# Cross attention on eight cores: the query maxima from 64 rows each, two heads side by side in the array, and one pool of PSUM banks

## The chip, the cores and the metric

The kernel runs on one Trainium2 chip, on 8 cores, each with its own engines: TensorE for matmuls (PE in the profile, its weight loads PEld), VectorE (DVE), ScalarE (ACT), GpSimd (POOL) and SyncE (SP), which issues DMAs. The cores don't exchange data. The metric is device microseconds of the slowest core; lower is better. Before the change the median of three runs is 548.96 us (548.79 to 550.58).

## The reference

A transformer block on 2048 tokens of width 256, in float32. `_ln` is a layer norm with gain and shift; a second attention looks at 1601 context tokens of width 192.

```python
def _attn(xq, xc, Wq, Wk, Wv, Wo, bo):          # 16 heads of 64
    q = (xq @ Wq).reshape(B, N, HEADS, D_HEAD)
    k = (xc @ Wk).reshape(B, S, HEADS, D_HEAD)
    v = (xc @ Wv).reshape(B, S, HEADS, D_HEAD)
    scores = jnp.einsum('bnhd,bshd->bhns', q, k) * D_HEAD ** -0.5
    attn = jax.nn.softmax(scores, axis=-1)
    return jnp.einsum('bhns,bshd->bnhd', attn, v).reshape(B, N, 1024) @ Wo + bo

x = _attn(_ln(x, g1, b1), _ln(x, g1, b1), Wq1, Wk1, Wv1, Wo1, bo1) + x
x = _attn(_ln(x, g2, b2), context, Wq2, Wk2, Wv2, Wo2, bo2) + x
x = _geglu_ff(_ln(x, g3, b3), Wp, bp, Wf, bf) + x   # a * gelu(gate) @ Wf
```

## The kernel before

Each core owns 256 queries and computes all keys and values for itself. The work is cut into 16 units: a unit is one pair of heads of one attention. Units 0 to 7 are the self-attention (2048 keys, 16 tiles of 128 keys), units 8 to 15 the cross attention (1601 keys, 13 tiles). Numbers are held in two parts, a high part rounded to fp32r and a low part, the difference; products of high and low parts are added where full precision is needed.

Per tile of a unit TensorE computes the scores of 128 keys against the 256 queries of both heads (`scores`, L835 and L841: two pairs of matmuls of 256 columns into one PSUM bank), ScalarE exponentiates them (L1067), GpSimd adds them into a running sum (L808), and TensorE multiplies them with the values (`weighted_values`, L855). L855 already uses the array in two halves: the weights of a head are 64 columns wide, head 0 goes to output partitions 0 to 63 and head 1 to 64 to 127. The row sums of a unit (`sum`, L962) are cut the same way. All other matmuls use the full width of the array.

While the tiles of unit u run, the keys, queries, values and maxima of unit u+1 are made, as "jobs" that are written by hand into lists: `PLACES` holds, for each unit and tile, what TensorE issues behind the scores of that tile (`k0` to `k3`: a chunk of keys, 512 wide in the self-attention, 400 to 402 in the cross attention; `q`; `v`; `m0` to `m7`: the maxima; `row`; `sum`; `y`; `pv`: the weighted values of the tiles so far). `BETWEEN` holds the jobs of three stretches without tiles: "start" (up to about 53 us), "change" (between the two attentions, about 300 to 328 us) and "end". VectorE and ScalarE go through the same jobs in the same order. Nothing is reordered at run time: each engine takes its list in order and waits on semaphores.

The softmax needs an upper estimate of each query's maximum over all keys. A job `m` (`max_pair`, L861) takes one key chunk and one tile of 128 queries, and issues two matmuls, one for each head. `k_both` of a head holds the high part of the keys in 64 rows and the low part in the other 64, and `q_hi` holds the high part of the queries twice, so a matmul over 128 rows gives high queries times (high + low) keys. VectorE reduces each of the two results to one column of `part_max` (L1231, in `job_part`, L1220); after the last job of a unit it reduces these to `query_max` (L1235), which TensorE transposes (`row`, L948), ScalarE negates, and a DMA places as a 65th row of the low query part, so that the second score matmul (65 rows) subtracts the maximum. There are 8 jobs `m` for each of 16 units, 128 in all, 256 matmuls.

PSUM has 8 banks: 2 for scores, 3 for the maxima (used in turn, L870), 1 for the weighted values, 2 for the other jobs ("work"). `Counts` (L418) gives each job of `WORK` the least recently used of the 2 work banks inside the units, and of 4 (work and score banks) in the stretches between. TensorE waits before a job until the last user of its bank has been read out (`taken`).

Of the kernel before, what the change touches and what calls it, by code (L numbers as in the profile page):

```python
# [7 lines left out]
ALU = mybir.AluOpType  # L8
ACT = mybir.ActivationFunctionType
AX = mybir.AxisListType  # L10

P = 128
HALF = P // 2
# [9 lines left out]
Q_TILES = QUERIES // P  # L23
# [16 lines left out]
K_CHUNKS = 4  # L40
# [60 lines left out]
def max_job(T, n):  # L101

    return ("max", T, n // Q_TILES, n % Q_TILES)
# [19 lines left out]
WARM = (20, 8, 8, 6, 15, 14, 9)  # L123
# [287 lines left out]
    return steps + stretch("end", UNITS)  # L411


WORK = ("turn", "ctx", "k", "q", "v", "row", "sum", "y", "yt", "lt")
SPLIT = ("k", "q")


class Counts:  # L418


    def __init__(self, steps):
        self.number, self.bank, self.uses, self.split, self.max_number = {}, {}, {}, {}, {}
        self.turned, self.value_last = {}, {}
        used = [0] * 4
        between = True
        for step in steps:
            between = step.tile is None
            for job in step.jobs:
                if job[0] == "max":
                    self.max_number[job] = 2 * len(self.max_number)  # L430
                if job[0] in WORK:
                    n = self.number[job] = len(self.number)

                    banks = range(4) if between else range(2)
                    self.bank[job] = min(banks, key=lambda b: (self.last(b, n), b))
                    used[self.bank[job]] += 1
                    self.uses[job] = used[self.bank[job]]
                if job[0] in SPLIT:
                    self.split[job] = len(self.split)
                if job[0] == "v":  # L440
                    self.value_last[job[1]] = job

    def last(self, bank, n):
        return max((m for job, m in self.number.items() if m < n and self.bank.get(job) == bank), default=-1)

    def uses_before(self, bank, tile, steps):

        count = 0
        for step in steps:
            if step.tile == tile:  # L450
                return count
            count += sum(1 for job in step.jobs if self.bank.get(job) == bank)


STEPS = schedule()
COUNTS = Counts(STEPS)
# [41 lines left out]
def xattn_block(nc, x, ctx, cols, bias, wqk, wv, wo, wp, wf, out):  # L498
    number, bank_of, uses = COUNTS.number, COUNTS.bank, COUNTS.uses
# [3 lines left out]
    with stack:  # L503
# [3 lines left out]
        def sem(name):  # L507
            return stack.enter_context(nc.semaphore(name))
# [17 lines left out]
        q_hi = [[sb(f"q_hi{b}{a}", [P, QUERIES], FP32R) for a in range(2)] for b in range(2)]  # L526
# [28 lines left out]
        k_both, k_one = [], []  # L555
# [39 lines left out]
        def psum(name):  # L595
            return stack.enter_context(nc.psum_tensor(name, [P, BANK], FP32))

        score_banks = [psum(f"scores{n}") for n in range(2)]
        max_banks = [psum(f"max_scores{n}") for n in range(3)]
        out_bank = psum("attn_out")  # L600
        work_banks = [psum(f"work{n}") for n in range(2)] + score_banks
        ff_banks = max_banks + [out_bank]

        x_loaded = [sem(f"x_loaded{g}") for g in range(GROUPS)]
# [39 lines left out]
        max_ready = sem("max_ready")  # L644
        max_taken = sem("max_taken")
        query_max_ready = sem("query_max_ready")
        work_ready = sem("work_ready")
        work_taken = [sem(f"work_taken{n}") for n in range(4)]
# [163 lines left out]
        def _(pe):  # L812
# [45 lines left out]
                                            start=(t == 0), stop=(t == LAYERS[layer].steps - 1))  # L858
                last.then_inc(values_used, 1)

            def max_pair(job):  # L861
                _, T, j, i = job
                start, width = LAYERS[layer_of(T)].max_chunks[j]
                if j == 0 and i == 0:
                    pe.wait_ge(hi_ready, COUNTS.split["q", T] + 1)
                if i == 0:
                    pe.wait_ge(taken(("k", T, j)), uses["k", T, j])
                for a in range(2):
                    n = COUNTS.max_number[job] + a
                    if n >= 3:  # L870
                        pe.wait_ge(max_taken, n - 2)
                    nc.tensor.matmul(max_banks[n % 3][:, 0:width], q_hi[T % 2][a][:, i * P:(i + 1) * P],  # L872
                                     k_both[T % 2][a][:, start:start + width],
                                     start=True, stop=True).then_inc(max_ready, 1)

            def keep_clock(transposes):


                for _ in range(transposes):
                    nc.tensor.transpose(max_banks[0][:, 0:P], ident[:, :], ident[:, :])  # L880

            def work_job(job, unit_tiles):
                kind, work = job[0], work_of(job)

                if uses[job] > 1:
                    pe.wait_ge(taken(job), uses[job] - 1)
                if bank_of[job] >= 2 and unit_tiles > 0:
# [101 lines left out]
            for step in STEPS:  # L989
                if step.tile is not None:  # L990
                    scores(*step.tile)
                    tiles += 1
                for job in step.jobs:
                    if job[0] == "max":
                        max_pair(job)
                    elif job[0] == "warm":
                        keep_clock(WARM[job[1]])
# [12 lines left out]


            keep_clock(20)
# [180 lines left out]
        def _(dve):  # L1193
# [26 lines left out]
            def job_part(job):  # L1220
                kind = job[0]
                if kind == "max":
# [233 lines left out]
```

## Time and profile before

| | us |
|---|---|
| median of 3 runs | 548.96 |
| the profiled execution | 549.34 |
| its span, first to last instruction, slowest core | 547.3 |
| spans of the 8 cores | 545.1 to 547.3 |
| TensorE busy with matmuls (PE) | 531.3 (97%) |
| VectorE busy | 373.0 (68%) |
| ScalarE busy | 306.6 (56%) |
| GpSimd busy | 291.3 (53%) |

"Busy" is the time in which an engine has at least one instruction under way. Matmuls overlap (one starts before the one ahead has ended), so what a matmul takes of TensorE's time is read from start to start in the timeline, not from its duration. A profile row gives line, engine, operation, output and inputs; 128*64 behind a matmul means 128 rows and 64 columns of the array. The "releaser" is what ended an idle time; "issue" means that the profile shows nothing that was waited for. The granted TensorE clock is 1.0 in all 40 slices of the span.

### The profile page before, as it was taken

What the parts mean: (1) busy time and instruction counts of PE and PEld (TensorE: products, weight loads), DVE (VectorE), ACT (ScalarE), POOL (GpSimd) and SP (SyncE); (2) the same over time, 40 slices, a digit from 0 to 9 for tenths busy, and PEclk for the clock granted to TensorE, in tenths of its full rate; (3) what the DMA queues carried; (4) which work ended last, traced back from release to release, by engine and by line L of the source; (5) the groups of instructions that cost most, each with busy time, mean ns of one, the idle gap of its engine ahead of it and who ended that gap; (6) DMA issues with size and microseconds to landing.
All of it is one profiled execution on the core that took longest, in us unless ns stands there. A gap on an engine that the chain in (4) does not pass through costs nothing.

```text
span 547.3 us, 9872 instructions; the slowest of 8 cores (545.1 to 547.3 us)
## 1 busy us (share of the span) xinstructions
PE 531.3 (97%) x3650; PEld 430.6 (79%) x3650; DVE 373.0 (68%) x658; ACT 306.6 (56%) x596; POOL 291.3 (53%) x228
## 2 busy tenths in 40 slices
PE   4899999999999999999999999999999999999997
PEld 4799877778778787787777987787878878776797
DVE  4784657767477674766944476579767676788874
ACT  4955546564554645546464647565555647566641
POOL 5330674747447374474867003856656565767700
PEclk9999999999999999999999999999999999999999
DMA  7640213031040220403112010321212144420000
GB/s 194 173 98 22 68 30 89 9 82 47 10 98 1 69 56 12 97 2 83 43 41 51 4 46 20 81 60 45 66 26 65 27 141 129 117 60 11 1 2 20
DMA packets 22558, 31.43 MB, mean 57 GB/s; under 512 B 3437, under 2 KB 15982, under 8 KB 22510
## 3 DMA queue, kind: packets, MB, share of 16 engines
q1 hardware_dynamic: 22510, 30.79, 22.1%
q8 instruction: 30, 0.49, 0.4%
q14 instruction: 18, 0.15, 0.1%
HBM read 15.53 MB, written 0.26 MB: 29 GB/s over the span
## 4 chain that ended last, share of the span: by engine, by line
PE 87%; DVE 7%; ACT 2%; DMA 1%; issue 1%; POOL 0%; SPq 0%; DVEq 0%; ACTq 0%
PE attn_out L855 19%; PE work L918 13%; PE scores L835 11%; PE work L932 11%; PE max_scores L872 9%; PE scores L841 9%; DVE part_max L1231 3%; PE scores L932 3%; PE work L970 2%; PE work L944 2%; PE max_scores L1041 2%; DMA v_sb<-x 1%; PE work L962 1%; PE scores L1022 1%; DVE k_both L1298 1%
## 5 line engine op out<-in xcount | busy, mean ns | idle before, releaser
L808 POOL TENSOR_TENSOR sums<-sums,probs 128x512 f32<-128x512 f32 (+1 forms) x194 | 252.4, 1301 | 100.4 <-ACT probs L1067 91.2
L1067 ACT ACTIVATE probs<-scores 128x512 f32<-128x512 f32 (+1 forms) x232 | 133.4, 598 | 91.8 <-PE scores L841 74.1
L1231 DVE TENSOR_REDUCE part_max<-max_scores 128x1 f32<-128x512 f32 (+2 forms) x256 | 147.0, 626 | 27.3 <-PE max_scores L872 25.1
L835 PE MATMUL scores<-q_hi,k_both 128*128 128x256 f32 (+1 forms) x464 | 129.0, 302 | 0.4 <-ACT probs L1067 0.4
L841 PE MATMUL scores<-q_lo,k_one 65*128 65x256 f32 (+1 forms) x464 | 120.2, 283 | 0.0
L1298 DVE TENSOR_TENSOR k_both<-work,k_both 64x512 fp32r<-64x512 f32 (+2 forms) x128 | 80.8, 631 | 55.4 <-ACT k_both L1140 54.0
L835 PEld LDWEIGHTS scores<-q_hi,k_both 128*128 128x128 f32 (+1 forms) x464 | 87.0, 188 | 24.3 <-issue 18.9
L855 PE MATMUL attn_out<-probs,v_sb 128*64 128x256 f32 x824 | 103.9, 386 | 0.0
L841 PEld LDWEIGHTS scores<-q_lo,k_one 65*128 65x128 f32 (+1 forms) x464 | 87.3, 188 | 2.3
L1140 ACT CAST k_both<-work 64x512 fp32r<-64x512 f32 (+2 forms) x128 | 68.4, 534 | 36.3 <-PE work L918 35.0
L855 PEld LDWEIGHTS attn_out<-probs,v_sb 128*64 128x64 f32 x824 | 53.7, 136 | 34.2 <-issue 7.8
L872 PE MATMUL max_scores<-k_both,q_hi 128*128 128x512 f32 (+2 forms) x256 | 79.1, 387 | 0.7 <-DVE part_max L1231 0.4
L808 POOL TENSOR_TENSOR sums<-probs 128x512 f32<-128x512 f32 x16 | 20.6, 1287 | 109.5 <-ACT probs L1067 105.8
L872 PEld LDWEIGHTS max_scores<-k_both,q_hi 128*128 128x128 f32 x256 | 42.3, 189 | 9.9 <-DVE part_max L1231 4.2
L1152 ACT COPY v_sb<-work 128x512 f32<-128x512 f32 (+1 forms) x41 | 23.3, 572 | 41.1 <-PE work L932 40.9
L932 PE MATMUL work<-w_v_parts,xn_hi 128*128 128x256 f32 x208 | 38.7, 288 | 0.0
L932 PEld LDWEIGHTS work<-w_v_parts,xn_hi 128*128 128x128 f32 x208 | 31.4, 189 | 3.4 <-issue 1.9
L1298 DVE TENSOR_TENSOR q_lo<-work,q_hi 64x256 fp32r<-64x256 f32 x28 | 11.8, 421 | 26.0 <-ACT q_hi L1145 25.8
L1303 DVE RECIPROCAL sum_recip<-work 128x256 f32<-128x256 f32 x14 | 24.5, 1752 | 3.6 <-PE work L962 3.6
L1333 DVE TENSOR_TENSOR x_own<-x_own,work 128x512 f32<-128x512 f32 x14 | 9.6, 686 | 21.7 <-PE work L970 21.7
L918 PE MATMUL work<-xn_hi,w_k_hi 128*128 128x512 f32 x64 | 21.7, 420 | 1.1 <-POOL xn_lo L792 1.1
L1145 ACT CAST q_hi<-work 64x256 fp32r<-64x256 f32 x56 | 20.6, 367 | 2.5 <-PE work L944 1.8
(161 smaller groups left out, 728.0 us busy)
## 6 DMA issues: line engine op xcount, KB each, us to landing
k_one<-k_both SPq DMA_DIRECT2D x64, 128.0 KB, 2.3
k_one<-k_both SPq DMA_DIRECT2D x48, 100.0 KB, 2.2
v_sb<-x SPq DMA_DIRECT2D x4, 512.0 KB, 8.1
w_v<-wv SPq DMA_DIRECT2D x8, 256.0 KB, 2.7
w_q<-wqk SPq DMA_DIRECT2D x16, 128.0 KB, 2.3
w_k_raw<-wqk SPq DMA_DIRECT2D x16, 128.0 KB, 2.4
w_o<-wo SPq DMA_DIRECT2D x16, 128.0 KB, 2.3
v_sb<-wp SPq DMA_DIRECT2D x4, 512.0 KB, 4.7
```

The lines of the kernel that those rows point to most:

```text
L808: nc.gpsimd.tensor_tensor(acc, probs[0:rows, (g - 1) % RING, :] if t == 1 else acc, probs[0:rows, g % RING, :], ALU.add).then_inc(sums_add ...
L835: nc.tensor.matmul(dst, k_both[b][a][:, cut], q_hi[b][a][:, :], start=True, stop=False)
L841: last = nc.tensor.matmul(dst, k_one[b][a][:, cut], q_lo[b][:, a, :], start=False, stop=True)
L855: last = nc.tensor.matmul(out_bank[a * HALF:(a + 1) * HALF, 0:QUERIES], values_of(Q)[0:m, t, col:col + HALF], probs[0:m, g % RING, a * QUE ...
L872: nc.tensor.matmul(max_banks[n % 3][:, 0:width], q_hi[T % 2][a][:, i * P:(i + 1) * P], k_both[T % 2][a][:, start:start + width], start=Tru ...
L918: last = nc.tensor.matmul(work[:, 0:width], (w_k_hi, w_k_lo)[part // 2][0:rows, part % 2, :], src[0:rows, start:start + width], start=(n = ...
L932: last = nc.tensor.matmul(work[0:m, (t % 2) * QUARTER:(t % 2 + 1) * QUARTER], src[0:rows, t * P:t * P + m], w_v_parts[Q % 2][0:rows, part, :],
L1067: nc.scalar.activation(probs[0:m, g % RING, :], score_banks[g % 2][0:m, :], ACT.Exp, scale=SCALE).then_inc(probs_ready, 1)
L1140: last = nc.scalar.copy(k_both[T % 2][a][rows, start:start + width], work[rows, 0:width])
L1231: nc.vector.tensor_reduce(part_max[:, a * Q_TILES + i, j:j + 1], max_banks[n % 3][:, 0:width], AX.X, ALU.max).then_inc(max_taken, 1)
L1298: last = nc.vector.tensor_tensor(lo, work_of(job)[rows, 0:width], hi.bitcast(FP32), ALU.subtract)
L1303: nc.vector.reciprocal(sum_recip[:, :], work_of(job)[:, 0:QUERIES]).then_inc(taken(job), 1)
```

## The change

The maxima are computed from the high parts alone: head 0 multiplies rows 0 to 63 of its `q_hi` and `k_both`, head 1 rows 64 to 127, so the two matmuls of a job `m` lie in two halves of the array's rows and are issued one behind the other into two different banks. The three banks of the maxima join the pool of the other jobs: inside the units all jobs and each half of an `m` share 5 banks (work 0 and 1, and the former maxima banks), between the units 7 (with the score banks, 4 in the stretch at the end), each time the least recently used. The semaphores of the maxima (`max_ready`, `max_taken`) are replaced by those of the pool, one count per bank; ahead of the reduction to `query_max` VectorE waits for the counts of all 16 partial maxima in place of one count. The lists `PLACES` and `BETWEEN` stay as they are, the order of instructions on each engine too.

```diff
 class Counts:
     def __init__(self, steps):
...
+        used, last = [0] * 7, [-1] * 7
+        final = max(k for k, step in enumerate(steps) if step.tile is not None)
+        for k, step in enumerate(steps):
+            if step.tile is not None:
+                banks = (0, 1, 4, 5, 6)
+            else:
+                banks = range(4) if k > final else range(7)
             for job in step.jobs:
-                if job[0] == "max":
-                    self.max_number[job] = 2 * len(self.max_number)
-                if job[0] in WORK:
-                    n = self.number[job] = len(self.number)
-
-                    banks = range(4) if between else range(2)
-                    self.bank[job] = min(banks, key=lambda b: (self.last(b, n), b))
-                    used[self.bank[job]] += 1
-                    self.uses[job] = used[self.bank[job]]
+                for part in parts_of(job):
+                    if part[0] in WORK:
+                        n = self.number[part] = len(self.number)
+
+                        bank = self.bank[part] = min(banks, key=lambda b: (last[b], b))
+                        last[bank] = n
+                        used[bank] += 1
+                        self.uses[part] = used[bank]
...
-        work_banks = [psum(f"work{n}") for n in range(2)] + score_banks
+        work_banks = [psum(f"work{n}") for n in range(2)] + score_banks + max_banks
...
-            def max_pair(job):
+            def max_pair(job, unit_tiles):
...
                 for a in range(2):
-                    n = COUNTS.max_number[job] + a
-                    if n >= 3:
-                        pe.wait_ge(max_taken, n - 2)
-                    nc.tensor.matmul(max_banks[n % 3][:, 0:width], q_hi[T % 2][a][:, i * P:(i + 1) * P],
-                                     k_both[T % 2][a][:, start:start + width],
-                                     start=True, stop=True).then_inc(max_ready, 1)
+                    part, rows = job + (a,), slice(a * HALF, (a + 1) * HALF)
+                    if uses[part] > 1:
+                        pe.wait_ge(taken(part), uses[part] - 1)
+                    if bank_of[part] in (2, 3) and unit_tiles > 0:
+                        pe.wait_ge(probs_ready, unit_tiles)
+                    nc.tensor.matmul(work_of(part)[:, 0:width], q_hi[T % 2][a][rows, i * P:(i + 1) * P],
+                                     k_both[T % 2][a][rows, start:start + width],
+                                     start=True, stop=True).then_inc(work_ready, 1)
...
                     for a in range(2):
-                        n = COUNTS.max_number[job] + a
-                        dve.wait_ge(max_ready, n + 1)
-                        nc.vector.tensor_reduce(part_max[:, a * Q_TILES + i, j:j + 1], max_banks[n % 3][:, 0:width], AX.X,
-                                                ALU.max).then_inc(max_taken, 1)
+                        part = job + (a,)
+                        dve.wait_ge(work_ready, number[part] + 1)
+                        nc.vector.tensor_reduce(part_max[:, a * Q_TILES + i, j:j + 1], work_of(part)[:, 0:width], AX.X,
+                                                ALU.max).then_inc(taken(part), 1)
                     if (j, i) == (K_CHUNKS - 1, Q_TILES - 1):
-                        dve.wait_ge(max_taken, n + 1)
+                        for earlier in [max_job(T, n) + (a,) for n in range(Q_TILES * K_CHUNKS) for a in range(2)]:
+                            dve.wait_ge(taken(earlier), uses[earlier])
                         nc.vector.tensor_reduce(query_max[:, :], part_max[:, :, :], AX.X,
                                                 ALU.max).then_inc(query_max_ready, 1)
```

## Rows read from the trace of the kernel before

**Rows 1.** The page: busy share of two engines; the chain that ended last.

```profile
PE 531.3 (97%) x3650; PEld 430.6 (79%) x3650; DVE 373.0 (68%) x658; ACT 306.6 (56%) x596; POOL 291.3 (53%) x228
PE 87%; DVE 7%; ACT 2%; DMA 1%; issue 1%; POOL 0%; SPq 0%; DVEq 0%; ACTq 0%
```

**Rows 2.** Busy time by stretch: window, length, PE, PEld, DVE, ACT, POOL, clock, DMA.

```profile
53.00:300.00 247.00, 245.60 (x1668) 193.12 (x1668) 166.00 (x250) 135.45 (x258) 150.90 (x117) 1.00 0.20 49
328.00:516.00 188.00, 186.16 (x1281) 147.10 (x1282) 137.56 (x235) 113.75 (x227) 121.58 (x93) 1.00 0.24 62
```

**Rows 3.** Timeline, PE: start, length, what; a job of 512 columns in unit 3.

```profile
158.31 0.29 PE L841 MATMUL scores<-q_lo,k_one 65*128 65x256 f32 x1
158.43 0.64 PE L872 MATMUL max_scores<-k_both,q_hi 128*128 128x512 f32 x2
158.90 0.28 PE L835 MATMUL scores<-q_hi,k_both 128*128 128x256 f32 x1
```

**Rows 4.** Timeline, PE: a job of 400 columns in unit 10.

```profile
387.10 0.53 PE L872 MATMUL max_scores<-k_both,q_hi 128*128 128x400 f32 x2
387.47 0.28 PE L835 MATMUL scores<-q_hi,k_both 128*128 128x256 f32 x1
```

**Rows 5.** Timeline, PE: from full width to column halves, behind 256, 512, 400 columns.

```profile
159.27 0.28 PE L841 MATMUL scores<-q_lo,k_one 65*128 65x256 f32 x1
159.47 0.87 PE L855 MATMUL attn_out<-probs,v_sb 128*64 128x256 f32 x6
...
154.15 0.40 PE L918 MATMUL work<-xn_hi,w_k_lo 128*128 128x512 f32 x1
154.47 0.44 PE L855 MATMUL attn_out<-probs,v_sb 128*64 128x256 f32 x2
...
390.07 0.53 PE L872 MATMUL max_scores<-k_both,q_hi 128*128 128x400 f32 x2
390.52 0.44 PE L855 MATMUL attn_out<-probs,v_sb 128*64 128x256 f32 x2
```

**Rows 6.** Timeline, PE: from the last pair of column halves back to full width.

```profile
155.17 0.39 PE L855 MATMUL attn_out<-probs,v_sb 128*64 128x256 f32 x2
155.49 0.39 PE L835 MATMUL scores<-q_hi,k_both 128*128 128x256 f32 x1
155.71 0.28 PE L841 MATMUL scores<-q_lo,k_one 65*128 65x256 f32 x1
```

**Rows 7.** Timeline, PEld, the same place: idle time and its releaser in brackets.

```profile
154.47 0.63 PEld L855 LDWEIGHTS attn_out<-probs,v_sb 128*64 128x64 f32 x8 [0.37 <-issue]
155.49 0.19 PEld L835 LDWEIGHTS scores<-q_hi,k_both 128*128 128x128 f32 x1 [0.39 <-issue]
```

**Rows 8.** Waits: who waited for whom, us in total, times, longest.

```profile
PEld max_scores L872 <- DVE part_max L1231: 4.2, 18, 0.7
PEld scores L835 <- ACT probs L1067: 3.5, 10, 0.4
PE work L948 <- DVE query_max L1235: 1.3, 3, 0.6
PEld work L932 <- DVE k_both L1298: 1.1, 1, 1.1
```

**Rows 9.** Timeline, all engines, two places where a bank is used again.

```profile
27.12 1.39 DVE L1298 TENSOR_TENSOR k_both<-work,k_both 64x512 fp32r<-64x512 f32 x2
27.71 0.30 PEld L932 LDWEIGHTS scores<-w_v_parts,xn_hi 128*128 128x128 f32 x2
...
366.53 2.02 DVE L1231 TENSOR_REDUCE part_max<-max_scores 128x1 f32<-128x400 f32 x4 [0.61 <-PE max_scores L872]
367.82 0.19 PEld L872 LDWEIGHTS max_scores<-k_both,q_hi 128*128 128x128 f32 x1
```

**Rows 10.** Timeline, DVE: the end of the maxima of one unit.

```profile
136.58 1.28 DVE L1231 TENSOR_REDUCE part_max<-max_scores 128x1 f32<-128x512 f32 x2
137.90 0.17 DVE L1235 TENSOR_REDUCE query_max<-part_max 128x4 f32<-128x16 f32 x1
```

More of the change, by code:

```diff
@@ L411, in schedule, with parts_of @@
     return steps + stretch("end", UNITS)
-WORK = ("turn", "ctx", "k", "q", "v", "row", "sum", "y", "yt", "lt")
+WORK = ("max", "turn", "ctx", "k", "q", "v", "row", "sum", "y", "yt", "lt")
 SPLIT = ("k", "q")
+def parts_of(job):
+    return [job + (a,) for a in range(2)] if job[0] == "max" else [job]
 class Counts:
     def __init__(self, steps):
[L422 to L427, printed above, removed]
-            for job in step.jobs:
-                if job[0] == "max":
-                    self.max_number[job] = 2 * len(self.max_number)
-                if job[0] in WORK:
-                    n = self.number[job] = len(self.number)
-                    banks = range(4) if between else range(2)
-                    self.bank[job] = min(banks, key=lambda b: (self.last(b, n), b))
-                    used[self.bank[job]] += 1
-                    self.uses[job] = used[self.bank[job]]
+        self.number, self.bank, self.uses, self.split = {}, {}, {}, {}
+        self.value_last = {}
+        used, last = [0] * 7, [-1] * 7
[5 more added lines that the diff above has]
+                banks = range(4) if k > final else range(7)
+            for job in step.jobs:
+                for part in parts_of(job):
[5 more added lines that the diff above has]
+                        self.uses[part] = used[bank]
                 if job[0] in SPLIT:
@@ L441, in __init__ @@
                     self.value_last[job[1]] = job
-    def last(self, bank, n):
-        return max((m for job, m in self.number.items() if m < n and self.bank.get(job) == bank), default=-1)
     def uses_before(self, bank, tile, steps):
@@ L451, in uses_before @@
                 return count
-            count += sum(1 for job in step.jobs if self.bank.get(job) == bank)
+            count += sum(1 for job in step.jobs for part in parts_of(job) if self.bank.get(part) == bank)
 STEPS = schedule()
@@ L643, in xattn_block @@
         sums_added = sem("sums_added")
-        max_ready = sem("max_ready")
-        max_taken = sem("max_taken")
         query_max_ready = sem("query_max_ready")
         work_ready = sem("work_ready")
-        work_taken = [sem(f"work_taken{n}") for n in range(4)]
+        work_taken = [sem(f"work_taken{n}") for n in range(7)]
         hi_ready = sem("hi_ready")
@@ L868, in max_pair, with keep_clock @@
                 for a in range(2):
-                    n = COUNTS.max_number[job] + a
-                    if n >= 3:
-                        pe.wait_ge(max_taken, n - 2)
-                    nc.tensor.matmul(max_banks[n % 3][:, 0:width], q_hi[T % 2][a][:, i * P:(i + 1) * P],
-                                     k_both[T % 2][a][:, start:start + width],
-                                     start=True, stop=True).then_inc(max_ready, 1)
-            def keep_clock(transposes):
+                    part, rows = job + (a,), slice(a * HALF, (a + 1) * HALF)
[6 more added lines that the diff above has]
+                                     start=True, stop=True).then_inc(work_ready, 1)
+            def keep_clock(transposes, bank):
                 for _ in range(transposes):
-                    nc.tensor.transpose(max_banks[0][:, 0:P], ident[:, :], ident[:, :])
+                    nc.tensor.transpose(bank[:, 0:P], ident[:, :], ident[:, :])
             def work_job(job, unit_tiles):
@@ L886, in work_job @@
                     pe.wait_ge(taken(job), uses[job] - 1)
-                if bank_of[job] >= 2 and unit_tiles > 0:
+                if bank_of[job] in (2, 3) and unit_tiles > 0:
                     pe.wait_ge(probs_ready, unit_tiles)
@@ L994, in _ @@
                     if job[0] == "max":
-                        max_pair(job)
+                        max_pair(job, tiles)
                     elif job[0] == "warm":
-                        keep_clock(WARM[job[1]])
+                        keep_clock(WARM[job[1]], out_bank if tiles == 0 else max_banks[0])
                     elif job[0] in WORK:
@@ L1009, in _ @@
                     behind.append(step.tile)
-            keep_clock(20)
+            keep_clock(20, max_banks[0])
             pe.wait_ge(ff_weights_ready, FF_PIECES)
```

## The prediction

> **What bounds the kernel now.** I read the page first, then busy time by stretch, then TensorE's timeline from start to start, then the waits. TensorE is busy 97% of the span and holds 87% of the chain that ended last, VectorE 7% [rows 1]; in the long stretches of units it is busy 245.6 of 247 us and 186.2 of 188, VectorE 166 and 138 [rows 2]. So what TensorE's queue takes or saves in the units arrives at the end almost whole. Two things in its timeline matter here. First, at full width matmuls follow each other with no seam: a maximum of 512 columns starts 0.12 us behind the last score matmul, and the two take 0.47 us until the next score matmul starts [rows 3], so one costs 0.235; of 400 columns the two take 0.37, one 0.184 [rows 4]. Second, the array is already used in halves, by the weighted values, and this shows both sides of it: two matmuls start within 0.01 us of each other (the rows say x2 from one start) and run side by side, but each change between full width and halves leaves a gap [rows 5, 6], and the loader stands still 0.37 to 0.39 us with no releaser but "issue" [rows 7].
>
> **The price of a change of mode.** Into halves: behind a score matmul of 256 columns the next start comes 0.20 to 0.21 us on (159.27 to 159.47) where 0.12 is usual; behind 512 columns 0.32 (154.15 to 154.47) where 0.235 is usual; behind 400 columns 0.27 (390.25, the second of the two from 390.07, to 390.52) where 0.184 is usual [rows 5]. So some 0.09 us pass while the last matmul runs out. Then the first load is not hidden: the first matmul back at full width, with 128 columns of weights, lasts 0.39 us against 0.28 for the next [rows 6], 0.10 more, and the one behind it starts later by as much (0.22 behind it, not 0.12).
>
> The Trainium skill, "TensorEngine Tiling (Array Packing)", Key Properties, says that changing the mode, as against the tile, drains TensorE. By that rule halves of rows cost what halves of columns cost here; the trace agrees for columns, and no run here shows rows. Without it the sum below would be that of the first rival.
>
> **The change part by part.** (a) The pair in two row halves. Counted over the written lists, 128 jobs m stand in 124 places (three places hold two or three in a row). 108 places have full-width work on both sides, 9 follow weighted values, 4 stand ahead of them, 3 are the runs. Today there are 168 changes of mode; with row halves 403.
>
> A plain place of 512 columns costs 0.12 + 2 x 0.235 = 0.59 us now. After: 0.21 into the mode, 0.10 for the open load, 0.32 from the start of the pair to the next start, and 0.10 for the open load there, 0.73: +0.14. One of 400: 0.12 + 0.37 = 0.49 now; 0.21 + 0.10 + 0.27 + 0.10 = 0.68 after, +0.19. There are 63 of the first (8 of unit 0, 55 of units 1 to 7) and 45 of the second (for units 9 to 15): 8.8 + 8.6 = 17.4 us. Next to weighted values one change is paid already, and only 0.32 + 0.10 (or 0.27 + 0.10) stand against two strides: 1 place of 512 gains 0.05, 12 of 400 come out even. In the runs each further job pays one stride for two: -0.18 for the run of three (0.19 - 2 x 0.184), nothing for the runs of two. Sum +17.2 us. This assumes that a pair takes one stride (the columns' halves do) and that both loads run side by side. Bounds: with nothing paid at the borders, -26.8 (64 x 0.235 + 64 x 0.184, the second matmul of every pair); with the two matmuls one behind the other and the borders paid, 17.2 + 26.8 = +44.0. I take +17.2, by the rows nearest in kind.
>
> (b) The pool of banks. It removes waits of maxima for their third-last predecessor: 4.2 us of loader time, and 1.1 us of a value job for the keys ahead of it [rows 8]. Part of the loader's 4.2 lies beside a running matmul; between 0 and -5.3 I take half, -2.7. It can also add waits, as a maximum now stands behind keys or values. I set each job's start against the read-out of the last user of its new bank: in "start" the second value job would take the bank of the second key chunk, free at 28.51 where it is wanted at 27.71, 0.8 us late, and "change" has one more like it; in the units none is late, and the narrowest is the sixth job m in unit 9's list, which is wanted at 367.82, where the bank is free after two of the four reductions from 366.53, at some 367.55 [rows 9]. Between 0 and +2.1 I take +1.
>
> (c) VectorE's wait for 16 counts in place of one, ahead of L1235. Today L1235 starts 0.04 us behind the last reduction [rows 10]. Behind it wait `query_max`, the transpose on TensorE, the negation and the DMA of the row. The counts but the last are long reached, and the two reductions ahead last 1.28 us, which covers looking at them; without that cover, at the 0.04 us that the one wait takes today, 15 more are 0.6 us a unit, and they reach TensorE only where it waits at L948 already (3 times, 1.3 us [rows 8]). Between 0 and +1.8 I take 0. The queues of SP and GpSimd get nothing new.
>
> (d) Where TensorE becomes slower, its waits for others shrink: 3.5 us for ScalarE's exponentials, 1.3 for `query_max` [rows 8]. Between 0 and -4.8 I take -2, since the added time stands at the maxima and not where these waits are.
>
> (e) The multiplication itself drops the low parts of the keys; the columns streamed stay the same, and with them the reductions of 0.64 us.
>
> Sum against the profiled execution: 549.34 + 17.2 - 2.7 + 1 - 2 = 562.8; that execution is 0.4 above the median of the runs, so 562.4.
>
> **The rivals.** First, a change to row halves costs nothing: then every pair takes one stride, -26.8, -2.7 and +1 give 520.8, and TensorE, faster by 5%, would wait more for ScalarE and VectorE: today's 4.8 us of such waits at most half again, so about 523. The point that decides is the price of both borders of a place together: at 0.235 us (0.184 for 400 columns), the one stride that the pair saves, nothing is left; below that the change gains. For it: VectorE and ScalarE have room [rows 2]. Against: the trace has two modes, and every change between them shows the gap in both directions, also behind a long matmul [rows 5 to 7].
>
> The Trainium skill, "TensorEngine Tiling (Array Packing)", Theoretical Speedup, gives up to 2x for 64 rows. By that alone the outcome is this rival; the borders decide, since each place holds one pair.
>
> Second, the borders are paid and the halves don't run together. If only the loads follow each other, 0.10 x 124 = +12.4: 575. If the matmuls do, +26.8: 589. For it: nothing here shows row halves in fp32r, both read the same column side and write all 128 partitions of two banks. Against: column halves of loads and matmuls both start together [rows 5].
>
> The Trainium skill, "TensorE: Matmul & The Clock Gate", Part 3, states 3.07x measured for four row tiles. An estimate from it: a pair takes 1.3 strides, 0.3 x 26.8 = +8, 570.5.
>
> Third, nothing comes of the halves: full-width behaviour, two strides, no border. Then only the banks are left, 547.5 to 549. For it: 65 rows cost as much as 128 [rows 3]. Against: 128*64 does run in halves.
>
> **How the numbers follow.** My forecast 0.70, the first rival 0.16, the second 0.10, the third 0.04. The forecast's own range is 551 to 575: a load hidden at entry takes 0.10 x 115 (the places entered from full width) off, and 0.10 a place more adds as much. The range reaches on to the second rival's 589; what is left out is the first rival and the third, 0.20. A run of this kernel tells about 0.3% from no change. Faster than that: the first rival and a little of the third, 0.17; within: 0.03; slower: the rest, 0.80.
>
> **What would show it.** In the trace after: the two maxima of a job start within 0.01 us of each other; behind a score matmul of 256 columns they start 0.21 later, and the next score matmul starts 0.32 to 0.33 behind a pair of 512 and lasts 0.39. The loader's idle time put down to "issue" in front of maxima and of what follows them comes with nearly every job m, before it and behind it. If instead the pair starts 0.12 behind the scores and the next start comes 0.235 on, the first rival holds. Starts 0.24 apart in a pair show the second. Waits of maxima for L1231 should be gone, and TensorE's wait for `query_max` no larger. The forecast fails on a time under 551 or on borders much under 0.09 + 0.10 us.

## The result and the profile after

The changed kernel takes 567.93 us (median of four runs, 566.76 to 568.5), the kernel before 549.3 on the same chip: slower, ratio 1.0328 [1.0314, 1.0342], some 18 us. Forecast were 562.4 us and a range of 551 to 589. Some executions of any of these kernels are several per cent longer, with one die or both at a lower granted clock; they are left out of the medians and ratios below. The profiled execution took 566.76 us, 17.4 more than that of before. The page after, where it answers to [rows 1], and two of its costliest groups (busy us, mean ns of one, idle us before it, releaser):

```profile
PE 547.0 (97%) x3650; PEld 414.4 (73%) x3650; DVE 376.3 (67%) x658; ACT 306.3 (54%) x596; POOL 289.8 (51%) x228
...
PE 90%; DVE 5%; ACT 2%; issue 1%; DMA 1%; POOL 0%; DVEq 0%
...
L837 PE MATMUL scores<-q_hi,k_both 128*128 128x256 f32 (+1 forms) x464 | 136.6, 318 | 0.4 <-ACT probs L1071 0.4
...
L837 PEld LDWEIGHTS scores<-q_hi,k_both 128*128 128x128 f32 (+1 forms) x464 | 87.2, 188 | 37.9 <-issue 33.1
```

TensorE's busy time grew by 15.7 us although each pair now streams its columns at once. The loader stood still for 33.1 us with no releaser but "issue" ahead of the first score matmul alone, in 115 places, where it was 18.9 us in 49 before. That is the sign of a change of mode, as in [rows 7].

Two places show the price, one of 512 columns in unit 3 and one of 400 and 402 in unit 14 (timeline of TensorE after: start, length, what; to be read from start to start beside [rows 3, 4]):

```profile
159.94 0.28 PE L843 MATMUL scores<-q_lo,k_one 65*128 65x256 f32 x1
160.15 0.49 PE L876 MATMUL max_scores<-k_both,q_hi 64*128 64x512 f32 x2
160.58 0.73 PE L922 MATMUL work<-xn_hi,w_k_hi 128*128 128x512 f32 x2
161.15 0.63 PE L922 MATMUL work<-xn_lo,w_k_hi 128*128 128x512 f32 x2
...
508.97 0.28 PE L843 MATMUL scores<-q_lo,k_one 65*128 65x256 f32 x1
509.19 0.44 PE L876 MATMUL work<-k_both,q_hi 64*128 64x402 f32 x2
509.56 0.39 PE L837 MATMUL scores<-q_hi,k_both 128*128 128x256 f32 x1
509.78 0.29 PE L843 MATMUL scores<-q_lo,k_one 65*128 65x256 f32 x1
```

The two heads' matmuls start within 0.01 us of each other (x2 from one start), so the halves run together. In the first place the pair starts 0.21 behind the scores and the next start comes 0.43 behind the pair: 0.10 of load that nothing hides, and 0.32 or 0.33 in which 512 columns stream and run out. The two starts from 160.58 then take 0.57, where the next two take 0.47: 0.10 more. From the last score start to 160.58 with that 0.10 added it is 0.74 us; full width took 0.59. In the second place it is 0.22, 0.37 and 0.10, 0.69; full width took 0.49.

The Trainium skill, "TensorEngine Tiling (Array Packing)", Key Properties, says that a change of mode drains TensorE. This trace agrees for halves of rows too: 0.21 us to the pair, where 0.12 is usual.

The waits after, which answer to [rows 8] (who waited for whom, us in total, times, longest):

```profile
PE max_scores L952 <- DVE query_max L1240: 1.9, 2, 1.2
...
PE work L952 <- DVE query_max L1240: 1.5, 2, 1.1
...
PEld scores L837 <- ACT probs L1071: 3.8, 11, 0.4
...
PEld work L876 <- DVE part_max L1235: 0.4, 1, 0.4
```

The maxima's wait for their own banks fell from 4.2 us to 0.4. But the two waits that were to shrink grew: `query_max` from 1.3 to 3.4, ScalarE's exponentials from 3.5 to 3.8.

Where the time went is best seen unit by unit. This table is worked out from the traces of core 0: us from the first score load of a unit to that of the next, units 2 to 5 and 10 to 13 as means. "Change" is the change of layers, which follows unit 7. The last four columns are experiments, told of below. In "halves only" two of core 0's numbers are not those of most cores: unit 7 and change takes 52.1 to 52.2 on the seven others, and unit 14 takes 26.6 on four of them.

| stretch | before | after | pool only | halves only | pool + lists | halves + pool + lists |
|---|---|---|---|---|---|---|
| unit 1 | 32.06 | 32.77 | 31.54 | 33.08 | 31.48 | 32.77 |
| units 2 to 5, each | 34.20 | 35.35 | 34.09 | 35.49 | 34.09 | 35.35 |
| unit 6 | 29.12 | 29.55 | 27.74 | 29.42 | 27.74 | 29.56 |
| unit 7 and change | 51.04 | 53.13 | 52.97 | 53.62 | 49.40 | 49.60 |
| unit 8 | 23.94 | 24.06 | 23.20 | 25.05 | 24.26 | 25.12 |
| units 10 to 13, each | 24.74 | 25.84 | 24.66 | 26.06 | 24.66 | 25.85 |
| unit 14 | 24.15 | 26.28 | 25.78 | 24.99 | 24.25 | 24.02 |

A unit of 512 columns has eight places: 8 x 0.14 is 1.12, and each of units 2 to 5 grew by 1.15. A unit of 400 has six plain ones: 6 x 0.19 is 1.14, and units 10 to 13 grew by 1.10. This is with the pool, which takes some 0.1 off a unit; from "pool only" to "after" units 2 to 5 grow by 1.26, so a place of 512 comes nearer to 0.16. What does not fit are unit 7 with the change of layers (+2.1) and unit 14 (+2.1), where the same prices for their places give 0.4 and 0.8.

**The change of layers.** TensorE's timeline after, core 4 (idle time and its releaser in brackets), then three lines of VectorE's:

```profile
331.97 0.39 PE L936 MATMUL scores<-w_v_parts,ctx_rest 128*128 128x256 f32 x2
333.47 0.27 PE L952 MATMUL work<-ident,query_max 128*4 128x128 f32 x1 [1.11 <-DVE query_max L1240]
334.35 0.39 PE L936 MATMUL work<-w_v_parts,ctx_hi 128*128 128x256 f32 x1 [0.61 <-ACT v_sb L1156]
334.57 0.28 PE L936 MATMUL work<-w_v_parts,ctx_lo 128*128 128x256 f32 x1
...
336.00 0.41 PE L936 MATMUL max_scores<-w_v_parts,ctx_lo 128*128 128x256 f32 x1
336.21 0.41 PE L936 MATMUL max_scores<-w_v_parts,ctx_hi 128*128 128x256 f32 x1
...
324.03 1.06 DVE L1235 TENSOR_REDUCE part_max<-work 128x1 f32<-128x400 f32 x2 [0.41 <-PE work L876]
...
332.45 0.57 DVE L1235 TENSOR_REDUCE part_max<-scores 128x1 f32<-128x402 f32 x1
333.15 0.17 DVE L1240 TENSOR_REDUCE query_max<-part_max 128x4 f32<-128x16 f32 x1
```

The transpose of the row waits 1.11 us for VectorE, whose 16 reductions run from 324.03 to 333.02, and the job behind it 0.61 for a bank that ScalarE reads late. Then the same matmuls take 0.41 us, not 0.28, and start 0.21 apart, not 0.12: the lower of the two clocks, 1.2 GHz, for some 3.4 us. It shows in the windows of this stretch (window, length, busy time of PE, PEld, DVE, ACT and POOL, granted clock, DMA share, GB/s), core 4 first, core 7 below:

```profile
312.00:345.00 33.00, 31.20 (x215) 27.76 (x214) 16.47 (x38) 19.72 (x41) 1.29 (x1) 0.95 0.08 21
...
312.00:345.00 33.00, 31.14 (x225) 27.35 (x225) 17.85 (x41) 20.50 (x44) 1.63 (x2) 1.00 0.08 21
```

Seven cores show 0.95. Core 7 waited as long (1.13 and 0.61) and kept its clock: there unit 7 and the change grew by 0.6 us, on the others by 1.5 to 2.1. The slow stretch reaches into unit 8 on some of them. With unit 8 added, the seven take 77.2 us, core 7 75.7, and before it was 75.0. So 1.5 us is the clock. Without it the stretch grew by 0.7, less than the 1.7 that the borders of its places would cost by the forecast's prices; so what does not fit here is the clock, and not the two waits by themselves.

**Unit 14.** VectorE and, in the last line, GpSimd after:

```profile
508.92 1.53 DVE L1235 TENSOR_REDUCE part_max<-max_scores 128x1 f32<-128x400 f32 x3
510.37 1.60 DVE L1267 TENSOR_TENSOR xn_lo<-v_sb,xn_hi 128x512 fp32r<-128x512 f32 x1
511.90 1.05 DVE L1235 TENSOR_REDUCE part_max<-work 128x1 f32<-128x402 f32 x2
513.08 0.17 DVE L1240 TENSOR_REDUCE query_max<-part_max 128x4 f32<-128x16 f32 x1
...
508.79 4.31 POOL L810 TENSOR_TENSOR sums<-sums,probs 128x512 f32<-128x512 f32 x3 [0.16 <-ACT probs L1071]
```

And the same place before, VectorE, then GpSimd:

```profile
494.38 0.68 DVE L1262 TENSOR_TENSOR xn_lo<-v_sb,xn_hi 128x512 fp32r<-128x512 f32 x1
494.98 1.04 DVE L1231 TENSOR_REDUCE part_max<-max_scores 128x1 f32<-128x402 f32 x2
496.06 0.17 DVE L1235 TENSOR_REDUCE query_max<-part_max 128x4 f32<-128x16 f32 x1
...
494.78 2.78 POOL L808 TENSOR_TENSOR sums<-sums,probs 128x512 f32<-128x512 f32 x2 [0.72 <-ACT probs L1067]
```

The feed-forward's subtraction took 0.68 us when it began in a pause of GpSimd, and takes 1.60 inside three sums in a row. It stands ahead of the last two reductions, so `query_max` is late by as much and TensorE waits 1.21 us for it; an idle time of 0.94 follows ahead of the matmuls that read `o_norm`; the profile puts it down to "issue", but they start 0.10 us behind the end of VectorE's `o_norm`.

The Trainium skill, "SBUF — State Buffer", section "SBUF: two separate sides", says that a VectorE operation with two SBUF inputs and a GpSimd operation that reads SBUF exclude each other for a whole instruction, whichever starts first. These rows agree: the added 0.92 us is less than one sum, 1.4. Whether the two meet is a matter of when TensorE gets there. On all eight cores the same subtraction takes 0.7 us before and in experiments 2 and 3, told of below, and TensorE doesn't wait for `query_max` in unit 14; in experiment 1 it takes 1.6 and TensorE waits 1.5.

### The profile page after: what moved, and what is told of

Same layout as the page of the kernel before. It is cut to its first block, busy times and chain, and to the rows that moved or that the text cites. A ratio compares the mean times of both kernels' runs of the same rounds, so it can differ in the third digit from the quotient of the medians.

```text
span 564.7 us, 10002 instructions; the slowest of 8 cores (563.7 to 564.7 us)
## 1 busy us (share of the span) xinstructions
PE 547.0 (97%) x3650; PEld 414.4 (73%) x3650; DVE 376.3 (67%) x658; ACT 306.3 (54%) x596; POOL 289.8 (51%) x228
## 4 chain that ended last, share of the span: by engine, by line
PE 90%; DVE 5%; ACT 2%; issue 1%; DMA 1%; POOL 0%; DVEq 0%
PE attn_out L857 19%; PE scores L837 13%; PE scores L843 9%; PE max_scores L922 9%; PE max_scores L936 6%; PE work L922 5%; PE max_scores L876 4%; PE work L936 4%; PE work L876 4%; DVE part_max L1235 3%; PE scores L936 2%; PE max_scores L948 2%; PE max_scores L1045 2%; PE max_scores L974 1%; PE max_scores L884 1%
## 5 line engine op out<-in xcount | busy, mean ns | idle before, releaser
L837 PEld LDWEIGHTS scores<-q_hi,k_both 128*128 128x128 f32 (+1 forms) x464 | 87.2, 188 | 37.9 <-issue 33.1
L1235 DVE TENSOR_REDUCE part_max<-max_scores 128x1 f32<-128x512 f32 (+2 forms) x145 | 86.7, 628 | 20.7 <-PE max_scores L876 15.1
L1303 DVE TENSOR_TENSOR k_both<-max_scores,k_both 64x512 fp32r<-64x512 f32 (+2 forms) x82 | 51.6, 629 | 41.2 <-ACT k_both L1144 40.3
L1235 DVE TENSOR_REDUCE part_max<-work 128x1 f32<-128x512 f32 (+2 forms) x105 | 63.2, 627 | 15.1 <-PE max_scores L876 7.7
L1144 ACT CAST k_both<-max_scores 64x512 fp32r<-64x512 f32 (+2 forms) x82 | 43.7, 533 | 23.4 <-PE max_scores L922 22.7
L876 PE MATMUL max_scores<-k_both,q_hi 64*128 64x512 f32 (+2 forms) x145 | 46.8, 465 | 0.0
L1303 DVE TENSOR_TENSOR k_both<-work,k_both 64x512 fp32r<-64x512 f32 (+2 forms) x44 | 27.8, 631 | 19.4 <-ACT k_both L1144 18.9
L876 PE MATMUL work<-k_both,q_hi 64*128 64x512 f32 (+2 forms) x105 | 37.7, 469 | 0.1
L1144 ACT CAST k_both<-work 64x512 fp32r<-64x512 f32 (+2 forms) x44 | 23.5, 534 | 13.3 <-PE work L922 12.9
L876 PEld LDWEIGHTS max_scores<-k_both,q_hi 64*128 64x128 f32 x145 | 18.5, 183 | 11.6 <-issue 4.1
L936 PE MATMUL max_scores<-w_v_parts,xn_hi 128*128 128x256 f32 x128 | 24.4, 294 | 0.0
```

The source lines that it names most:

```text
L837: nc.tensor.matmul(dst, k_both[b][a][:, cut], q_hi[b][a][:, :], start=True, stop=False)
L876: nc.tensor.matmul(work_of(part)[:, 0:width], q_hi[T % 2][a][rows, i * P:(i + 1) * P], k_both[T % 2][a][rows, start:start + width], start= ...
L936: last = nc.tensor.matmul(work[0:m, (t % 2) * QUARTER:(t % 2 + 1) * QUARTER], src[0:rows, t * P:t * P + m], w_v_parts[Q % 2][0:rows, part, :],
L1144: last = nc.scalar.copy(k_both[T % 2][a][rows, start:start + width], work[rows, 0:width])
L1303: last = nc.vector.tensor_tensor(lo, work_of(job)[rows, 0:width], hi.bitcast(FP32), ALU.subtract)
```

## The experiments

Times are medians, ratios against the kernel before on the same chip.

**1. The pool alone.** One pool of banks, but the maxima over all 128 rows, so without the multiplication by high parts alone:

```diff
-                    part, rows = job + (a,), slice(a * HALF, (a + 1) * HALF)
+                    part, rows = job + (a,), slice(0, P)
```

> Edit: the changed kernel, but each maximum is again a matmul over all 128 rows; only the pool of banks (and VectorE's wait for 16 counts) is left of the change. Theory (the borders of the halves make the change slow, the pool gives nothing because VectorE's reductions, not the banks, set the end of the places where maxima waited): 549 +- 1 us, no mode change at the maxima, waits of maxima for the reductions gone and TensorE's waits for query_max larger instead. Rival (the term of the prediction, 2.7 saved and 1 lost): 547.5. Rival (the pool itself costs the part of the 18.6 us that the borders don't explain): 550.5 or more.

550.0 us, ratio 1.0018 [1.0008, 1.0028], at the upper end of what was expected. The table shows that this near nothing is two things: units 1 to 6 and 8 to 13 are 3.5 us shorter, and unit 7 with the change, and unit 14, together 3.6 longer. Of the 3.6, 1.5 is the clock again: core 1 kept it in the change and takes 51.47 there, where core 0 takes 52.97. The waits of TensorE in this run:

```profile
PE max_scores L952 <- DVE query_max L1240: 2.3, 2, 1.5
PE work L952 <- DVE query_max L1240: 2.0, 2, 1.4
```

So the lateness of `query_max` needs no row halves. TensorE gets through the units sooner, arrives at VectorE's two tightest places earlier and waits there.

**2. The halves alone.** Three banks in turn as before, operands cut to row halves:

```diff
-                    nc.tensor.matmul(max_banks[n % 3][:, 0:width], q_hi[T % 2][a][:, i * P:(i + 1) * P],
-                                     k_both[T % 2][a][:, start:start + width],
+                    rows = slice(a * HALF, (a + 1) * HALF)
+                    nc.tensor.matmul(max_banks[n % 3][:, 0:width], q_hi[T % 2][a][rows, i * P:(i + 1) * P],
+                                     k_both[T % 2][a][rows, start:start + width],
```

> Edit: the kernel before, with its three banks for the maxima, but the two matmuls of a job over 64 rows each in the two halves. Theory (borders are the cost): +17.2 us by the sum over 124 places, so 566.5 +- 1.5; a pair starts within 0.01 us, 0.21 behind a score matmul, and the next start comes 0.42 behind a pair of 512. Rival (the halves in themselves are free and the pool's new waits cost): 523 to 530. Rival (the pool's credit was real and is now missing): 569 to 570.

568.92 us, ratio 1.0360 [1.0344, 1.0377]. Expected were 565 to 568, so it missed by 0.9. The whole loss comes with the row halves: +1.29 in each of units 2 to 5, 0.16 a place. Units 0 to 14 together grew by 17.1 us on the three cores that kept their clock, and by 18.5 to 18.8 on the five others. Those had 3.4 us at the lower clock too, core 0 in the change and four cores in unit 14; the slowest core of the profiled execution is one of them. With the halves the pool gives 1 us (by the ratios 1.8). Of TensorE's waits for `query_max` this is left:

```profile
PE work L949 <- DVE query_max L1236: 0.7, 2, 0.4
```

So here they shrank, from 1.3 us: their growth came with the pool.

**3. Both heads in the same rows.** The changed kernel with the second head's operands in rows 0 to 63 too, so that its maxima are those of other numbers:

```diff
-                    part, rows = job + (a,), slice(a * HALF, (a + 1) * HALF)
+                    part, rows = job + (a,), slice(0, HALF)
```

> Edit: the changed kernel, but the second head's maximum is taken from rows 0 to 63 as the first head's (there lie the low parts of its keys, so its shift of the softmax is another number). Both matmuls of a job use the same half of the rows, the mode changes stay. Theory (a pair in two halves runs side by side and saves one stride; the borders cost more): the saved stride goes, 64 x 0.235 + 64 x 0.184 = 26.8 us more than the changed kernel, 594 +- 3, starts in a pair 0.18 to 0.24 apart. Rival (the halves don't give anything, the time is that of two matmuls one after the other anyway): 568, as the changed kernel.

587.27 us, ratio 1.0694 [1.0675, 1.0713]. TensorE, a place of unit 3:

```profile
162.71 0.28 PE L843 MATMUL scores<-q_lo,k_one 65*128 65x256 f32 x1
162.92 0.72 PE L876 MATMUL work<-k_both,q_hi 64*128 64x512 f32 x2
163.56 0.74 PE L922 MATMUL max_scores<-xn_hi,w_k_hi 128*128 128x512 f32 x2
```

The mode stays, and with it both borders: 0.21 ahead of the pair as before. The pair lasts 0.72, not 0.49: one stride more, since one half works twice. Each of units 2 to 5 is 1.8 us longer than in the changed kernel (8 x 0.235 is 1.88). So the changed kernel does run the heads side by side, and with the borders paid either way that is worth 19.3 us (by the ratios 20.1). The expected 594 +- 3 was missed, too high by 6.7 us. Most of that lies in unit 7 with the change and unit 14: they were to grow by 1.5 us each and became 0.7 and 0.8 us shorter than in the changed kernel. All eight cores kept their clock in the change here, and unit 14's subtraction met a pause.

**4. The row one job later in the change of layers.** The changed kernel with one move in two lists, TensorE's and ScalarE's:

```diff
-        "... m.5 v.5.6 m.6 m.7 v.6.0 row v.6.1 v.6.2",
+        "... m.5 v.5.6 m.6 m.7 v.6.0 v.6.1 row v.6.2",
-        "table.1 v.5.3 v.5.4 v.5.5 row v.5.6 v.6.0 v.6.1 v.6.2",
+        "table.1 v.5.3 v.5.4 v.5.5 v.5.6 v.6.0 row v.6.1 v.6.2",
```

> Edit: the changed kernel; in the stretch between the two attentions the job row stands one value job later in TensorE's list and two value copies later in ScalarE's. Theory (there VectorE's 16 reductions bound the stretch: TensorE stands 1.1 us for query_max and 0.6 for a bank that ScalarE frees late, and behind this standstill the granted clock falls to half for 3.4 us on 7 of 8 cores, about 1.5 us more): all three go, 565 +- 0.8, clock 1.0 at 335 us on all cores. Rival (the wait moves to the scores of the next unit and the clock falls there): 567 to 568.

564.87 us, ratio 1.0286 [1.0267, 1.0304]: 3.1 us back, as expected. The granted clock is 1.00 on all eight cores in this stretch. A part of the wait only moved, as the rival had it: unit 8 takes 25.1 us, 1.05 more than in the changed kernel, since TensorE now stands at its first scores until the DMA has placed the row (core 0):

```profile
335.48 0.36 PE L843 MATMUL scores<-q_lo,k_one 65*128 65x256 f32 x1 [0.84 <-DMA q_lo<-max_rows]
```

**5. Two pieces of the feed-forward behind the row.** The changed kernel with unit 14's list changed:

```diff
-        "m5 m6 ff1",
+        "m5 m6",
-        "sum ff2 pv row wo",
-        "",
+        "sum pv row wo",
+        "ff1 ff2",
```

> Edit: the changed kernel; in unit 14 two splits of feed-forward weights (ff1, ff2), which stand between the maxima in VectorE's list, go behind the job row. Theory (unit 14 is 2.1 us longer than before where the borders explain 0.8, because such a split takes VectorE 1.60 us when it meets a sum of GpSimd's and 0.68 when it doesn't, and TensorE stands 1.21 us for query_max): unit 14 from 26.28 to some 25.0 us, the run 566.6 +- 0.6. Rival (VectorE is late there for the 16 counts or for the bank of a maximum, not for the split): unit 14 stays at 26.3, 567.9.

565.76 us, ratio 1.0304 [1.0286, 1.0321]: 2.2 back (by the ratios 1.3). Unit 14 falls to 24.0, under its length before and under the 25.0 expected; the time, 566.0 to 567.2 by the expectation, is just under that too. The change is that of the changed kernel, and here cores 1 and 3 kept their clock in it.

**6. Two jobs m in a run.** The changed kernel with lists in which two jobs of one chunk stand together, mostly behind weighted values, and unit 14's feed-forward later:

```diff
-        "m0 k2 pv",
-        "m1 k3",
-        "m2",
-        "pv v0 pv",
-        "m3 lk",
...
+        "pv m0 m1",
+        "k2",
+        "k3",
+        "pv m2 m3 v0",
+        "lk",
```

> Edit: the changed kernel with other lists: the two jobs m of one key chunk stand one behind the other, in most units three of these four runs directly behind weighted values, whose places are moved for that; ff1 and ff2 of unit 14 behind the row. Theory (what costs are the changes of mode, per place and not per pair): 249 changes in place of 403 (168 before); by the prices of the trace 29.5 us less than the changed kernel and 11.2 less than the one before, 538, with up to 6 us of new waits for banks, as a run takes 4 of the 5: 538 to 544. Rival (the price goes with the pairs): 566 to 568. Rival (VectorE can't take four results at a time, TensorE waits for banks): 550 or more.

570.83 us, ratio 1.0395 [1.0376, 1.0413]: missed by 27 us at the nearer end. TensorE in a run, unit 3:

```profile
155.72 0.50 PE L876 MATMUL work<-k_both,q_hi 64*128 64x512 f32 x2
156.05 0.40 PE L876 MATMUL max_scores<-k_both,q_hi 64*128 64x512 f32 x2
156.38 0.39 PE L837 MATMUL scores<-q_hi,k_both 128*128 128x256 f32 x1
```

Two pairs take 0.66 us (the first 0.33 holds its open load, the second the run-out), so a run is cheap, as meant. But `query_max` and `o_norm` come late: TensorE is idle for 33.8 us of the span (16.0 before), among them 1.94 ahead of the matmuls that read `o_norm` in each of units 10 to 13.

**7. The same lists at full width, three banks.** The kernel before with the lists of 6.

> Edit: the kernel before (maxima over 128 rows, three banks of their own) with the lists of the run of two. Theory (the gain of the runs is that of the halves): 160 changes in place of 168, -1.3 us, and waits for the three banks, as a run needs four: 548 to 553. Rival (the lists themselves are better, whatever the width): as fast as the run of two in halves.

602.76 us, ratio 1.0975 [1.0957, 1.0993]: missed. Two jobs need four banks at once, there are three, and TensorE's maxima waited 27.6 us for VectorE. It separates nothing.

**8. The pool with both lists.** Experiment 1 with the edits of 4 and 5.

> Edit: the pool of banks with maxima over 128 rows, with the row later in the stretch between the attentions and ff1 and ff2 of unit 14 behind the row. Theory (the pool does save some 3 us of waits in the units, and loses them in these two places, where VectorE sets the end): 546.5 +- 0.8. Rival (the pool saves nothing): 549 or more.

545.91 us, ratio 0.9940 [0.9926, 0.9955]: 0.6% under the kernel before, as expected. Unit 7 with the change takes 49.4, 1.6 less than before, and unit 8 0.3 more. The two lists with the three banks of the kernel before were not run, so how the 3.3 us divide between pool and lists is open. In the trace before, the three waits for `query_max` lie in units 0, 6 and 8, none in the two places that the lists mend; that speaks for the pool, but does not show it.

**9. The halves with both lists.** The changed kernel with the edits of 4 and 5; from 8 it differs in the operands' rows alone.

> The changed kernel with both list edits that were tried one at a time: the row of the key means one value job later in the change of layers, and the feed-forward's pieces 1 and 2 of unit 14 behind the row. It differs from the pool-and-lists kernel (545.9 us) in one place only, the rows of the maxima's operands. Theory: the two lists' gains were -3.1 and -1.9 us, in two places that do not touch, so they add: 567.9 - 5.0 = 562.9 +/- 0.7 us, and the distance to the pool-and-lists kernel is 17.0 us, the +17.2 that the borders were priced at. Rival: a part of the changed kernel's loss was VectorE's lateness, which the row halves share with the lists; then the distance is 14 us or less, and this kernel comes to 560 or below. Rival: one list's gain was the other's as well (both are waits of a late VectorE): 564.5 or more.

563.2 us, ratio 1.0252 [1.0235, 1.0269], as expected. The two lists' gains nearly add, 4.7 us together. The distance to 8 is 17.3 us (by the ratios 17.1): the row halves by themselves, priced at 17.2.

**10. Runs of two at full width with the pool.** Experiment 6 with the edit of 1.

> The kernel with two neighbouring tiles' maxima in a run (570.8 us), with the one pool of banks as it was there, but all 128 rows for the maxima. It tells whether the row halves gain anything once two pairs stand together. By the pairs' rows a place of two costs with row halves 0.43 us of column time (two starts, 0.21 each, beside each other for both heads) + the border's 0.10 open load and 0.11 wait, and with full width four matmuls of 0.21: for 512 columns 0.84 against 0.43 + 0.34 = 0.77 or so. Theory A (the halves gain a little in a run, and the loss of the runs kernel is VectorE's and the waits for banks): full width is slower by 2 to 8 us: 573 to 579. Theory B (the pool hides it, since VectorE sets the time in those places whatever TensorE takes): the same within 2 us, 569 to 573. Theory C (the borders cost more in a run than they give): full width is faster, 560 or below.

579.2 us, ratio 1.0547 [1.0531, 1.0562], 8.4 slower than 6, just past the 2 to 8 that were expected if the halves gain in a run. TensorE in a run:

```profile
156.56 0.73 PE L876 MATMUL work<-k_both,q_hi 128*128 128x512 f32 x2
157.13 0.62 PE L876 MATMUL max_scores<-k_both,q_hi 128*128 128x512 f32 x2
157.59 0.28 PE L837 MATMUL scores<-q_hi,k_both 128*128 128x256 f32 x1
```

1.03 us for two jobs here, 0.66 in 6, less the 0.10 of load behind them: 0.27 for the halves at such a place. So the sign turns where two pairs share the borders, one of them already paid by the weighted values. What made 6 slow is the placement: this run differs from experiment 1 in the lists alone, and is 29 us slower.

## Why the prediction was right in its sign and its main term, and short by 5.5 us

The borders came out as priced. The 5.5 us lie, but for 0.5, in the pool and the waits, (b) and (d): put at -3.7 us together, they came to +1.3, what is left of 18.6 without the 17.3 of the borders.

**The borders, (a): held.** Each part showed in the rows: 0.21 into the mode, 0.10 for either open load, a pair in one stride. The +17.2 came back as 17.3 between experiments 8 and 9. That it agrees to 0.1 is partly luck, as errors of both signs cancel: units 1 to 6 pay 8.2 us, where their places give 6.7, and units 8 and 14 pay 0.6, where they give 2.1. One sign was put loosely: the next score was to start 0.32 behind a pair, and it starts 0.42, since the pair's own open load lies in that distance. The sum had counted it.

**The waits that shrink, (d): failed.** They were to give 2 us, as slack that a slower TensorE uses up. The halves alone (experiment 2) show how little there is: the waits for `query_max` fall from 1.3 us to 0.7, those for the exponentials grow from 3.5 to 3.8. In the changed kernel the waits for `query_max` are 3.4, and that is the pool's doing: without halves, in experiment 1, they are 4.3. The sum had the slower TensorE in it, but not that the pool brings TensorE to the end of VectorE's chain sooner.

**The pool, (b): both its sizes failed.** The credit put at 2.7 measured 3.5 in the units of experiment 1, and the price put at 1 measured 3.6. The price was looked for in the wrong place. Every job was set against the read-out of its bank; what came late was VectorE's result behind it, in the change and in unit 14. In the change a fallen clock came on top, 1.5 us, for which the sum had no term. The two lists give 3.1 and 2.2 us.

The runs make a chain: -3.3 us from the kernel before to 8, +17.3 from 8 to 9, +4.7 from 9 to the changed kernel, 18.7 in all; measured 18.6. That they add up proves nothing, as each begins where the last one ends. The test in it is the 17.3, and the -3.3 and +4.7 may hold what the lists give apart from those stalls.

**The 16 counts, (c): nearly.** `query_max` starts 0.13 us behind the last reduction (513.08, where the last two end at 512.95), 0.04 in [rows 10]: 0.09 a unit, not nothing, and it lies on the two late paths.

**The rivals.** The first (a free change, 523) falls by the timeline: a plain place pays 0.37 to 0.39 at its borders and saves one stride of 0.235 or 0.184. The second falls by experiment 3: matmuls in turn look otherwise and cost 19.3 us more. Loads in turn, its weaker form, fall by the loader's rows: a pair's two loads take 0.19 us in the changed kernel (from 160.15), 0.30 in experiment 3 (from 162.91). The estimate of 1.3 strides, 570.5, is nearer to the measured time than the forecast, but by chance: with it the next start would come 0.50 us behind a pair of 512 (0.10 of load, 1.3 strides of 0.235, 0.09 to run out), and it comes 0.43. The third falls by the starts.

Open stays why core 7 kept its clock in the change of layers after a standstill as long as the others' (in experiment 5 it was cores 1 and 3, in experiment 1 core 1), what the two lists would give the kernel before, and how much of experiment 6's loss a better placement would give back.

## What to carry to other kernels

Price a packed matmul by its two borders, from any place of the same trace where the mode already changes; a lone pair between full-width work lost here (0.37 against 0.235), and two pairs in a row behind other halves won 0.27. A wait that is taken away can come back at the next place where another engine is the later one: look for that engine's own chain, not just for the buffer, before the credit is written down. A change without a difference can be a gain and a loss of one size: alone the pool gave nothing, and with two edits of the lists the kernel was 3.3 us faster.

## What was not expected of the hardware

- A standstill of TensorE of 1.7 us (1.11 and 0.61) within 2 us was followed, on seven of eight cores, by about 3.4 us at the lower clock (matmuls of 0.41 us, not 0.28). The lower clock cost 1.5 us. That the standstill brings it is not shown: in experiment 2 the same 3.4 us came in unit 14 on four cores whose TensorE had not been idle for more than 0.13 us at a time in that unit's maxima.
- A VectorE subtraction took 0.68 us in a pause of GpSimd's sums and 1.60 beside them; TensorE waited 1.21 us for what stood behind it.
